# Two programs in a row, routing and then experts, made one: twelve full expert blocks run while the last twelve tiles are routed

### Which function is being tuned?

```python
router_weights = softmax(xf @ rw + rb)            # T = 4096 tokens, E = 8 experts
topw, topi = top_k(router_weights, 2)
topw = softmax(topw)
combine = zeros((T, E)).at[arange(T)[:, None], topi].add(topw)
h = gelu(einsum('td,edf->etf', xf, w1) + b1[:, None, :], approximate=False)   # F = 512
eo = einsum('etf,efd->etd', h, w2) + b2[:, None, :]
out = einsum('etd,te->td', eo, combine)
x = layernorm(x + out, ln3_g, ln3_b)
```

### What does the change do?

The routing block and the experts' block become one program, `mixture`, so that no barrier stands between them. Before that, inside attention, SP loads `b1` and `b2` expert by expert in the odd slots 17 to 31 and `w2` in slot 32. In slots 61 and 62 DVE counts how many full blocks of 256 rows each expert has from the first 20 tiles, and fills a table for 12 of them; the assert shows that there are always so many. POOL waits at attention's end for the second routing's scatters.

In `mixture` the 12 early blocks stand ahead of the rest. PE, ACT and DVE run them between the steps of the last router. Each early block has tiles of its own for its rows (`first_x`) and its results (`first_res`), and ACT instead of DVE copies its turned rows. `w1` has four buffers instead of two. SP writes the padding after the early blocks' loads, and then waits for the padding, the table and the late scatters before it loads block 12. POOL issues the 24 late scatters first, then the results of blocks 0 to 3, then two transfers for each late block with one of an early block behind it until the early ones are out. The first and second router share their tiles, with waits for the first one's scatters. There are 39 blocks as before: 12 early, 27 late. The table of the late ones is computed by `BlockTable` with fewer DVE operations on 27 entries instead of 39. The first lines of the diff also stand for many that only declare tiles.

```diff
+EARLY = 12
+assert TOPK * 128 * EARLY_TILES - (E_ - 1) * BLK >= EARLY * BLK
...
+class BlockTable:
...
+    def spans(self, v, link, blocks, tri):
+
+        link(v.tensor_tensor(self.end3[:], tri[:], blocks[:].unsqueeze(1).to_broadcast([1, E_, E_]), ALU.mult))
+        link(v.tensor_reduce(self.end[:], self.end3[:], AX.X, ALU.add))
+        link(v.tensor_tensor(self.start[:], self.end[:], blocks[:], ALU.subtract))
+
+    def bases(self, v, link, first_row):
+
+        v.tensor_scalar(self.base[:, E_:E_ + 1], self.end[:, E_ - 1:E_], -float(BLK), float(NULL_ROW), ALU.mult, ALU.add)
+        link(v.scalar_tensor_tensor(self.base[:, 0:E_], self.start[:], -float(BLK), first_row, ALU.mult, ALU.add))
+
+    def fill(self, v, link, experts, rows, done):
+
+        many = lambda ap: ap[:].unsqueeze(1).to_broadcast([1, self.entries, E_])
+        v.tensor_tensor(self.delta[:], self.base[:, 1:E_ + 1], self.base[:, 0:E_], ALU.subtract)
+        link(v.tensor_tensor(self.past[:], self.number[:], many(self.end), ALU.is_ge))
+        v.tensor_reduce(self.passed[:], self.past[:], AX.X, ALU.add)
+        link(v.tensor_tensor(self.moved3[:], self.past[:], many(self.delta), ALU.mult))
+        v.tensor_scalar(self.expert_f[:], self.passed[:], float(E_ - 1), None, ALU.min)
+        link(v.tensor_reduce(self.moved[:], self.moved3[:], AX.X, ALU.add))
+        link(v.scalar_tensor_tensor(self.row_f[:], self.moved[:], self.base[:, 0:1], self.begin[:], ALU.add, ALU.add))
+        v.tensor_copy(experts, self.expert_f[:])
+        v.tensor_copy(rows, self.row_f[:]).then_inc(done, 1)
+
+
...
+        def load_biases(e):
+            sp.dma_start(b1[:, e], t["L0_xattn_e_b1"][e].rearrange("(c p) -> p c", p=128), allow_slow_non_contiguous=True).then_inc(moe_in, 16)
+            sp.dma_start(b2[:, e], t["L0_xattn_e_b2"][e].partition_broadcast(128)).then_inc(moe_in, 16)
...
+            if 16 <= n < 16 + 2 * E_ and n % 2:
+                load_biases(n // 2 - E_)
+            if n == 16 + 2 * E_:
+                sp.dma_start(w2[:], t["L0_xattn_e_w2"].rearrange("e (c p) d -> p e c d", p=128)).then_inc(moe_in, 16)
+        sp.wait_ge(moe_in, 16 * (2 * E_ + 1))
...
+        def full_blocks():
+
+            link, region = table_link, tables["region"][0:1]
+            count, sizes = counts_early[0:1, :], tables["jt"][:, 1:11]
+            second_router.await_(dve, "counts_read", 1)
+            link(v.tensor_tensor(full3[:], count.unsqueeze(2).to_broadcast([1, E_, 10]), sizes.unsqueeze(1).to_broadcast([1, E_, 10]), ALU.is_ge))
+            link(v.tensor_reduce(full[:], full3[:], AX.X, ALU.add))
+            early_table.spans(v, link, full, tables["tri"])
+            link(v.tensor_scalar(room[:], early_table.start[:], -1.0, float(EARLY), ALU.mult, ALU.add))
+            link(v.scalar_tensor_tensor(blocks_done[:], room[:], 0.0, full[:], ALU.max, ALU.min))
+            link(v.scalar_tensor_tensor(rows_begin[:], blocks_done[:], float(BLK), region, ALU.mult, ALU.add))
...
+            if (n, u) == (61, 3):
+                full_blocks()
+            if (n, u) == (62, 3):
+                early_table.bases(v, table_link, tables["region"][0:1])
+                early_table.fill(v, table_link, counts_tab[0][:, 0:EARLY], counts_tab[1][:, 0:EARLY], early_table_done)
...
+        second_router.await_(pool, "scattered", 16 * TOPK * GB * (SECOND_TILES // GB))
...
+def mixture(nc, ctx, t, x2_all, counts_tab, rows_dram, out, banks, shared, tables, counts_early, early_done, early_router):
...
+                wait(sp, up_done, FC * (j - W1S + 1))
+                sp.dma_start(w1[r][:], t["L0_xattn_e_w1"][bass.ds(e, 1)].rearrange("a d f -> d (a f)")).then_inc(w1_in[r], 16)
...
+            def load_first(n, r):
+                j = number(n, r)
+                at = row_of(j)
+                wait(sp, x_turned, j - 3)
+                sp.dma_start(first_x[j][:], rows_dram[bass.ds(at, BLK)].rearrange("(a p) r -> p a r", p=128)).then_inc(first_in[r], 16)
+                load_weights(n, r)
...
+            first_turns(sp, load_first)
+            sp.wait_ge(consts, CONSTS)
+            sp.dma_start(rows_dram[NULL_ROW:NULL_ROW + SPARE * BLK].rearrange("(a p) r -> p a r", p=128),
+                         pad[:, E_:PADS].rearrange("p n a r -> p (n a) r")).then_inc(padded, 16)
+            sp.wait_ge(last_count, 1)
+            for e in range(E_):
+                at = sp.value_load(pad_row[0:1, e:e + 1], min_val=0, max_val=NULL_ROW - BLK)
+                sp.dma_start(rows_dram[bass.ds(at, BLK)].rearrange("(a p) r -> p a r", p=128), pad[:, e]).then_inc(padded, 16)
+            sp.wait_ge(table_done, 1)
+            sp.wait_ge(padded, 16 * (E_ + 1))
+            router.await_(sp, "scattered", 16 * TOPK * LATE_TILES)
+            late_turns(sp, load_late)
...
+                    if is_block(n, r, 1):
+                        router.counts()
                     up(*follower(n, r))
+                if is_block(n, r, 0):
+                    router.await_(pe, "shift_done", 1)
+                if is_block(n, r, 1):
+                    router.await_(pe, "counts_read", 1)
...
+            router.await_(pe, "copied", LATE_GROUPS)
             turn(0, 0)
             turn(0, 1)
             up(0, 0)
-            turns(pe, body)
+            first_turns(pe, body)
+            pe.wait_ge(table_done, 1)
...
+            def copy_first(j):
+                act.wait_ge(x_turned, j + 1)
+                wait(act, up_done, FC * (j - 1))
+                nc.scalar.activation(xt[j % 2][:], xb[j % 2][:, 0:BLK], ACT.Copy).then_inc(first_copied, 1)
...
+            def first_body(n, r):
+                j = number(n, r)
+                gelu(n, r)
+                if j + 2 < EARLY:
+                    copy_first(j + 2)
+                if j == 0:
+                    for g in range(LATE_GROUPS):
+                        router.copy_rows(g, 1)
+                if j == 1:
+                    router.exp_gap()
+
+            for g in range(LATE_GROUPS):
+                router.copy_turned(g)
+            copy_first(0)
+            copy_first(1)
+            router.exp_logits()
+            for g in range(LATE_GROUPS):
+                router.copy_rows(g, 0)
+            first_turns(act, first_body)
+            act.wait_ge(table_done, 1)
+            late_turns(act, gelu)
...
+                if isinstance(n, int):
+                    if j == 0:
+                        router.places(count_all)
+                        router.weigh()
+                    if j == 1:
+                        last_blocks_needed()
+                    if j == 2:
+                        late_table()
...
+            router.scatter(range(LATE_TILES))
+            for j in range(4):
...
+                    place_first(j, a)
+            for j in range(EARLY, BLOCKS):
+                for a in range(NT2):
+                    place(j, a)
+                if 8 + j - EARLY < NT2 * EARLY:
+                    place_first((8 + j - EARLY) // NT2, (8 + j - EARLY) % NT2)
```

461 lines of the change are left out of this document (231 added, 230 removed).

### Where does the old version spend its time?

The page is one execution under the profiler, slowest core; times in us unless marked ns, Lnnn a source line. Parts: engine busy times, 40 slices in busy tenths (PEclk is TensorE's granted clock), DMA queues, the critical chain, the costliest instruction groups (busy, mean ns, idle before and its releaser), DMA issues. The chain is left out here.

```text
span 721.4 us, 17958 instructions
## 1 busy us (share of the span) xinstructions
PE 547.9 (76%) x6026; PEld 399.3 (55%) x6065; DVE 381.4 (53%) x1093; ACT 361.4 (50%) x805; POOL 373.3 (52%) x517
## 2 busy tenths in 40 slices
PE   3698887998979888988867976330089999999591
PEld 1344554656556565665545754230079999999440
DVE  6756556666666657558735472163024444444174
ACT  2136566787776766667655545120044444444132
POOL 4126666755473574544587147407414554545465
PEclk9569999999998989998886658555589999999897
DMA  5965448475674756566526001093144444545352
GB/s 141 250 163 136 113 109 207 96 203 128 153 173 96 193 112 143 121 148 134 112 90 157 4 11 46 7 198 111 37 126 140 142 144 134 141 146 146 97 196 88
DMA packets 127040, 91.87 MB, mean 127 GB/s; under 512 B 26137, under 2 KB 116505, under 8 KB 126969
## 3 DMA queue, kind: packets, MB, share of 16 engines
q1 hardware_dynamic: 122424, 81.56, 46.6%
q0 software_dynamic: 4544, 9.38, 3.9%
HBM read 52.14 MB, written 38.24 MB: 125 GB/s over the span
## 5 line engine op out<-in xcount | busy, mean ns | idle before, releaser
L875 DVE TENSOR_REDUCE row_max<-bank 128x4 f32<-128x512 f32 (+1 forms) x256 | 168.3, 668 | 139.8 <-PE bank L589 136.9
L764 ACT ACTIVATE probs<-bank 128x512 f32<-128x512 f32 (+1 forms) x256 | 149.5, 596 | 79.5 <-PE bank L596 77.0
L589 PE MATMUL bank<-k_pack,q_pack 48*128 48x128 bf16 (+1 forms) x1024 | 106.7, 233 | 19.9 <-issue 8.8
L1492 POOL DMA_INDIRECT result_dram<-result,where x78 | 74.8, 958 | 83.4 <-DVE result L1437 59.8
L1021 POOL TENSOR_SCALAR_AFFINE_SELECT probs<-probs 128x512 f32<-128x512 f32 x128 | 80.3, 636 | 68.0 <-ACT probs L764 67.6
L589 PEld LDWEIGHTS bank<-k_pack,q_pack 48*128 48x128 bf16 x1024 | 63.4, 101 | 81.0 <-issue 57.7
L596 PE MATMUL bank<-q_pack,k_pack 50*128 50x128 bf16 (+1 forms) x1024 | 107.7, 237 | 0.4 <-ACT probs L764 0.4
L1401 ACT ACTIVATE hidden<-bank,b_all 128x256 f32<-128x256 f32 x156 | 64.8, 472 | 76.9 <-PE bank L1355 76.2
L1365 PEld LDWEIGHTS bank<-w_all,hidden 128*128 128x128 f32 x624 | 75.6, 192 | 2.0
L1365 PE MATMUL bank<-w_all,hidden 128*128 x624 | 75.8, 275 | 0.0
L1355 PE MATMUL bank<-x_t,w 128*128 128x256 f32 x312 | 75.3, 385 | 0.0
(11 more groups left out here) (294 smaller groups left out, 951.4 us busy)
## 6 DMA issues: line engine op xcount, KB each, us to landing
q_pack<-q_dram SPq DMA_DIRECT2D x64, 192.0 KB, 4.8
w<-in_L_xattn_e_w SPq DMA_DIRECT2D x39, 256.0 KB, 2.7
q_dram<-q_parts SPq DMA_DIRECT2D x16, 384.0 KB, 3.2
k_pack<-k_dram SPq DMA_DIRECT2D x32, 192.0 KB, 4.2
k_pack<-k_dram SPq DMA_DIRECT2D x32, 180.0 KB, 3.8
x_rows<-rows_dram SPq DMA_DIRECT2D x39, 130.0 KB
q_dram<-q_parts SPq DMA_DIRECT2D x16, 256.0 KB, 3.3
f_y<-result_dram SPq DMA_DIRECT2D x16, 256.0 KB, 5.6
```

Source lines behind the costliest of these rows:

```text
L589: mm = nc.tensor.matmul(bank[:, i * keys_n:(i + 1) * keys_n], q_pack[r0:r0 + ROWS, r_n, a, j_n * SQ:(j_n + 1) * SQ], k_pack[r0:r0 + ROWS, ...
L764: nc.scalar.activation(probs[0:keys, n % 2, 4 * u:4 * u + 4].rearrange("p h q -> p (h q)"), t_bank[u % 2][0:keys, :], ACT.Exp, scale=SCORE ...
L875: v.tensor_reduce(row_max[:, h % 2, j, NAT_SIDE[u], 4 * (u // 2):4 * (u // 2) + 4], n_bank[u % 2][:, 0:4 * keys].rearrange("p (h k) -> p h ...
L1492: nc.gpsimd.indirect_dma_start(result_dram, bass.IndirectOffsetOnAxis(ap=where[r][:, a:a + 1], axis=0), res[r][:, a, :], None).then_inc(pl ...
```

### What were the times without the change?

| | us |
|---|---|
| median of 3 runs | 724.23 |
| the runs | 722.42, 724.23, 726.95 |
| the profiled execution, its own time | 723.16 |
| its span in the trace | 721.4 |
| attention: start to the last x2 (POOL L1073) | 0 to 463.8 |
| routing: PE's first to POOL's last scatter | 467.5 to 516.6 |
| experts: first turn to last down | 524.2 to 674.5 |
| results placed, last sum, end | 674.5 to 721.4 |

### What did the forecast say?

Routing was taken as bound by POOL's scatters and the experts behind it by PE. Overlapping them saves 41.3 us and attention pays 1: 723.16 - 41.3 + 1 = 682.9, stated as 683 us for the median, range 674 to 697.

### Faster or slower?

Run time went down by 4.8%.

The changed kernel takes **692.16 us** (median of four runs, 689.25 to 698.03) against 725.59 us of the kernel before on the same chip (722.42 to 728.43): ratio **0.9518, 95% interval 0.9474 to 0.9562**. The forecast was 683 us with a range of 674 to 697. So the direction and the range held, and the likeliest time was 9 us too low; 692.16 lies just above the 675 to 691 to which the prediction gave 78%, in the margin that it had added for a late padding, slowed scatters and a visible `w2`. The profiled execution is one of 693.32 us with a span of 691.5.

The account below looks back on a forecast made before the run.

Parts of the forecast that it names:

- What bounds the kernel: Routing is bound by POOL's queue of scatters, 1.276 us each; the experts behind it by PE, 3.73 us a block.
- Start and block 0: Routing's start: early turns delay the exponential 0.9 us, block 0 delays places; first late scatter at 490.5 instead of 486.3.
- Scatters: POOL's 24 late scatters in routing: 29.34 us from first to last, the last landing at 522.1.
- Rival 2: Late scatters slow beside DVE's work, up to 0.47 us each: block 12 11 us late, 694 us; chance 5%.
- Early blocks: Early blocks on PE during routing: 3.73 us each, down 9 ended by 519.2, then PE stands 5.8 us.
- the last starts at 519.8 and lands 2.2 us later: Last late scatter on POOL before block 12: landed at 522.1, ending last, 2.9 us behind the padding.
- last lands 3.3 us later: Last of eight end paddings, after 8.72 us of issuing on SP: landed at 519.2, 2.9 us ahead of the scatters.
- small form of rival 1: Padding ahead of block 12 uses up 2.9 us of slack: up to 5 us, 685 to 690; within the 78%.
- rival 1: Padding or clock decides: early blocks at 7.3 us, block 12 at 546, end 695 to 708; in full 10%.
- the sign of being wrong: Ahead of block 12, SP's wait ended by the padding; listed among observations that would show the forecast wrong.
- Block 12: First late block: rows at 525.0 after register load and landing; low clock, down 10 ends at 530.8.
- Attention: Loads of w2, b1 and b2 moved into attention: 1 us taken, 0 if hidden, 7 uncovered, 15 at most.

Follow-up runs that it names:

- e1: Changed kernel with the 910 KB of spare padding written behind block 3's loads instead of block 11's; 691.06 us, ratio 0.9523 to the kernel before.
- e2: As e1, and the eight end paddings of 130 KB issued in pairs behind the loads of blocks 7 to 10; 688.60 us, ratio 0.9502.
- e4: Changed kernel with the 910 KB of spare padding written a second time, to an unused tensor in DRAM; 699.15 us, ratio 0.9656 to the kernel before.
- e6: Changed kernel with eight early blocks instead of twelve; 705.09 us.
- e5: As e2, and the late routing's steps go ahead of the first early block on PE, DVE and ACT; 682.51 us, ratio 0.9382 to the kernel before.

### Why was the prediction right, and where it was not?

The prediction's direction, range and main chain held. One step of the sum failed, and it made up most of the error.

- *What bounds the kernel.* Right: POOL's line of scatters in routing and PE behind it, one behind the other. The gain is the overlap of the two.
- *Start and block 0.* The first late scatter was forecast at A + 26.7 and came at A + 25.8; the clock came up in up 0 (3.12 us) as assumed. The second exponential and its table changes were hidden. The Trainium skill, "ScalarE: Activation LUTs", section "What ACT_TABLE_LOAD costs", gives each switch some 2.66 us; by that the scatters would have been 1.5 to 2 us later than forecast, and they were 0.9 sooner, so the trace doesn't bear it out here.
- *Scatters.* 23 steps in 29.33 us (492.06 to 521.39), forecast 29.34. Rival 2 didn't occur: the mean is 970 ns, as in the kernel before. The lock of GpSimd's port that the Trainium skill tells of ("SBUF — State Buffer", section "SBUF: two separate sides") shows in none of the runs: the mean of the 24 is 964 to 970 ns in all of them.
- *Early blocks.* Down 9 ended at A + 55.5 (521.79), forecast A + 55.4.
- **The step that failed: "the last starts at 519.8 and lands 2.2 us later", and with it the padding whose "last lands 3.3 us later".** Both landings came from rows in which the queues had room. The change moved the padding from the start of the scatters to their end, with nothing behind it that could cover it, and put all of it (1.95 MB) there at once. Measured: 9.24 us for the scatter, 8.2 to 9.5 for the eight paddings, and 10.89 instead of 8.72 us to issue them. The scatter's landing is 7.0 us over its term. The padding's end, forecast 2.9 us ahead of the scatters, comes some 9 us later than forecast (A + 64.2 against A + 55.4) and so together with theirs. The prediction took only SP's time for issuing from the rows and gave the 910 KB no time to land, though they took 8.3 us in the trace of before. It named this wait as the small form of rival 1, up to 5 us and 685 to 690; it came out larger. Of its signs, the pause on PE (4 to 8 us, measured 12.04) and the turn of block 12 (524 to 528, measured 533.83) missed, and the sign of being wrong, a wait of SP that the padding ends, was missed by 0.2 us only. The runs e1, e2, e4 and e6 show the cause. The Trainium skill, "DMA: Bandwidth & Descriptors", section "Anatomy of one DMA — SWDGE (gpsimd) path", fits one such DMA as about 2.0 us plus its bytes at 436 GB/s, an estimate of 2.15 for a scatter of 66,560 bytes; the rows agree where the queues are free (2.23, 2.31) and are some three to four times that where they are full (6.2 and 9.24 in the two profiles of the changed kernel).
- *Block 12.* From the landing to the turn 3.2 us (2.9 forecast); turn, up 11 and down 10 at the low clock 6.5 us (5.8 forecast).
- *The rest.* From block 12's turn to the last down's end 108.85 us (533.83 to 642.68), and 108.2 by the forecast (525.0 to 633.2). POOL's added early results cost nothing, as forecast.
- *Behind the last down.* 46.9 us forecast as unchanged, 48.8 measured: 1.9 us at the very end, unforeseen and unexplained.
- *The sum.* 682.9 for the profiled execution and 1.07 more for the median are 684, not the 683 stated; against 684 the median is 8 us too low.
- *Attention.* Forecast 1 us, 2.4 in the profile. The loads are covered, but the profile of before on which the sum rests was one with a short attention; the same kernel also ran at 730.2 us.

### What carries over to other kernels?

A landing time is a reading of the queues as they were. When a change moves a bulk transfer, ask for its own landing, and for what will be issued right behind it: here 910 KB took 8.3 us to land before the change, and 9.3 and 7.7 in the two profiles after it, and what cost time was that eight more transfers, the last scatters and the wait for all of them came to stand behind it. Spread what has no reader yet over the stretch in which the queues have room, and do this before reordering anything else: while the padding came last, scatters that started 2.9 us sooner were worth nothing. And where one stage varies from run to run, compare runs from its end, or a gain of 1% can't be seen.

### What did the runs show of the hardware?

- With the padding in the queues, the DMA engines' share read 1.19 to 1.25 in three windows of 4 us, at 225, 150 and 142 GB/s (rows of 520 bytes); with the padding spread, 148 GB/s went with a share of 0.62. A scatter's landing grew from 2.3 to 6.2 and 9.2 us in two profiles, and to 10.1 with 910 KB more.
- Transfers of SP and of POOL that are in the queues together can land together: the last padding and the last scatter within 0.2 us of each other, in both profiles of the changed kernel and in both with the loads back.
- The times at which the clock changes in attention aren't fixed by the program: A lay at 463.83, 467.70 and 470.56 in three profiles of one kernel, and the time behind A at 259.3, 259.3 and 259.6. So the spread of these three executions, 1%, is attention's.
- PE's pause of 12.04 us ahead of block 12 cost 2.4 us more by the clock (up 11 1.73 and down 10 0.69 longer); in e5, with no pause, it stayed at its full level.
